# VectorE's order of work within an attention head: accumulators, row maxima, context

**Profiler page.** One profiled execution on the slowest core, in us unless ns is written; L12 is line 12 of the kernel. 1 busy time (PEld: TensorE's weight loads), 2 busy tenths in 40 slices (PEclk: granted clock), 3 DMA queues, 4 the chain that ended last, 5 costly groups with the idle time before them and its releaser, 6 DMA issues.

```text
span 3316.3 us, 44490 instructions
## 1 busy us (share of the span) xinstructions
PE 3050.4 (92%) x15376; PEld 1576.7 (48%) x15376; DVE 2023.9 (61%) x3474; ACT 993.4 (30%) x1782; POOL 699.5 (21%) x977
## 2 busy tenths in 40 slices
PE   3799999999999589999999999999999999999998
PEld 3456666656656334443444444444444444444444
DVE  7666676676675555555555656555555555665565
ACT  3465555555555311111111111111111111111112
POOL 3254444454444111101101201101101110210120
PEclk8899999999999899999999999999999999999999
DMA  3332332332334020100100000010010010010002
GB/s 127 96 102 84 89 106 80 96 97 82 102 88 129 13 89 0 38 1 0 38 1 0 21 18 0 0 39 1 0 38 0 0 38 1 0 38 1 0 0 89
DMA packets 93155, 144.74 MB, mean 44 GB/s; under 512 B 6352, under 2 KB 54480, under 8 KB 92880
## 3 DMA queue, kind: packets, MB, share of 16 engines
q1 hardware_dynamic: 93008, 142.64, 13.9%
HBM read 100.67 MB, written 41.94 MB: 43 GB/s over the span
## 4 chain that ended last, share of the span: by engine, by line
PE 58%; DVE 6%; issue 1%; DVEq 0%; ACT 0%; ACTq 0%
PE bank L74 20%; PE bank L76 19%; PE bank L75 19%; DVE mid_lo L1204 3%; DVE mid_hi L1202 2%; DVE mid L1199 1%; DVE x_all L1273 0%; PE bank L1162 0%; DVEq L1198 0%; DVEq L1088 0%; ACT yT L1189 0%; DVEq L1268 0%; DVE acc L1212 0%; DVEq L1273 0%; ACT silu_t L1174 0%
## 5 line engine op out<-in xcount | busy, mean ns | idle before, releaser
L1199 DVE SCALAR_TENSOR_TENSOR mid<-bank,mid_scale,silu_t 128x512 f32<-128x512 f32 x512 | 384.1, 750 | 847.9 <-PE bank L76 847.9
L1170 ACT ACTIVATE silu_t<-bank,g_unscale 128x512 f32<-128x512 f32 x512 | 352.1, 688 | 1776.7 <-PE bank L76 1776.7
L1204 DVE TENSOR_TENSOR mid_lo<-mid,mid_hi 128x512 f16<-128x512 f32 x512 | 444.5, 868 | 17.6
L741 DVE TENSOR_REDUCE row_max<-bank 128x1 f32<-128x128 f32 (+3 forms) x512 | 228.0, 485 | 311.2 <-PE bank L626 309.0
L74 PE MATMUL bank<-hT_hi,w_even 128*128 (+1 forms) x1024 | 394.8, 386 | 16.0 <-ACT silu_t L1174 8.2
L75 PE MATMUL bank<-hT_lo,w_even 128*128 (+1 forms) x1024 | 393.5, 384 | 0.0
L74 PE MATMUL bank<-hT_hi,w_odd 128*128 (+1 forms) x1024 | 393.2, 384 | 0.0
L75 PE MATMUL bank<-hT_lo,w_odd 128*128 (+1 forms) x1024 | 392.3, 383 | 0.0
L76 PE MATMUL bank<-hT_hi,w_even 128*128 (+1 forms) x1024 | 392.3, 383 | 0.0
L76 PE MATMUL bank<-hT_hi,w_odd 128*128 (+1 forms) x1024 | 391.9, 383 | 0.0
L655 PE MATMUL bank<-p,v 128*128 128x512 f32 (+3 forms) x1024 | 314.5, 451 | 12.9 <-POOL p L1014 12.9
(11 more groups left out here) (175 smaller groups left out, 4667.1 us busy)
## 6 DMA issues: line engine op xcount, KB each, us to landing
rows<-qk_split SPq DMA_DIRECT2D x64, 512.0 KB, 2.9
w_even<-rows SPq DMA_DIRECT2D x128, 256.0 KB, 4.4
w_even<-rows SPq DMA_DIRECT2D x128, 128.0 KB, 2.6
w_f<-wg SPq DMA_DIRECT2D x10, 1024.0 KB, 5.0
w_f<-wu SPq DMA_DIRECT2D x10, 1024.0 KB, 7.2
w_f<-wd SPq DMA_DIRECT2D x10, 1024.0 KB, 9.7
x_all<-x SPq DMA_DIRECT2D x8, 512.0 KB, 9.1
x_t<-x SPq DMA_DIRECT2D x8, 512.0 KB, 5.9
```

The source lines that it names most:

```text
L741: nc.vector.tensor_reduce(row_max[:, h % 2, qt:qt + 1], bank[qt % 2][:, 0:(qt + 1) * P], AX.X, ALU.max).then_inc(max_done, 1)
L1170: nc.scalar.activation(silu_t[:, j % 2], g_bank[j % 2][:], ACT.Silu, scale=g_unscale[:, p:p + 1]).then_inc(silu_done, 1)
L1199: nc.vector.scalar_tensor_tensor(mid32[:, j % 2], u_bank[j % 2][:], mid_scale[:, p:p + 1], silu_t[:, j % 2], ALU.mult, ALU.mult).then_inc( ...
L1204: nc.vector.tensor_tensor(mid_lo[:, j % 2], mid32[:, j % 2], mid_hi[:, j % 2], ALU.subtract).then_inc(mlo_done, 1)
```

**Timings so far.**

| | us |
|---|---|
| median of 3 runs | 3312.86 |
| lowest, highest | 3307.04, 3314.26 |
| the profiled execution: its time, its span | 3318.08, 3316.3 |

**Reference program.**

```python
def attn(x, wqkv, wo):                       # B=8, S=512, H=16, D=64
    q, k, v = split(einsum('bsh,hf->bsf', x, wqkv))
    q, k = rope(q), rope(k)
    logits = einsum('bqhd,bkhd->bhqk', q / sqrt(D), k) + causal
    probs = softmax(logits)
    return einsum('bhqk,bkhd->bqhd', probs, v).reshape(b, s, H * D) @ wo

def ffn(x, Wg, Wu, Wd):                      # 8 experts, 256 -> 1024 -> 256
    return sum(silu(x @ wg) * (x @ wu) @ wd for wg, wu, wd in zip(Wg, Wu, Wd))

sa, ca, ga, sb, cb, gb = modulation(c)       # ga, gb kept away from 0
x = x + ga * attn(layernorm(x) * (1 + ca) + sa, wqkv, wo)
x = x + gb * ffn(layernorm(x) * (1 + cb) + sb, Wg, Wu, Wd)
```

**Change tried.** In each head but the very last, VectorE no longer takes the first two row maxima of the next head before it empties the pair of projection banks; all four maxima follow behind that work, and the context stays last. No operation is added or removed, and the other engines' programs stay as they are.

```diff
--- before.py
+++ after.py
@@ -854,8 +854,6 @@
                         for h in range(H):
                             g = h // HG
                             more = not last or h + 1 < H
-                            if more:
-                                maxima(b, h + 1, (0, 1))
 
                             if h % HG == 0:
                                 if not first and g in (1, 2):
@@ -872,7 +870,7 @@
                             else:
                                 rotate(b, g + 2, K, turn(b, h - 1))
                             if more:
-                                maxima(b, h + 1, (2, 3))
+                                maxima(b, h + 1, range(TT))
                             if not first or h >= 1:
                                 finish_context(*before(b, h))
                                 split_context(*before(b, h))
```

**Effect.** The kernel needs nearly the same time, 0.5% more.

| | us |
|---|---|
| before, median of 5 runs | 3312.86 (3307.04 to 3314.5) |
| changed, median of 5 runs | 3327.58 (3325.64 to 3332.76) |
| ratio, 95% interval | 1.005 [1.0037, 1.0064] |
| changed, the profiled execution: time, span | 3327.58, 3325.8 |

The change makes the kernel 14.7 us slower. The forecast was 3306 us, with a range from 3299 to 3315 us.

What follows compares the result with a forecast made beforehand. TensorE was taken to bound attention where the change acts. Seven batches, each 1.4 us less at modulate and 0.3 us more before the transposes, give 7.7 us, counted as 7 us: 3306 us, range 3299 to 3315 us.

Steps and rivals of the forecast that it cites:

- The first maximum ends over 1 us ahead of TensorE, so these heads keep their time.: Ordinary heads: the first maximum ends at about 603.4 to 603.6, TensorE reads the third score tile at 604.74; no change.
- rival forecast of 3320 us: Slower side: TensorE waits more behind modulate, before the transposes and behind the statistics, 7 x 1.0 = 7 us; chance 0.10.
- The modulate head (head 12) would be 1.4 us shorter.: Head with modulate: first cast escapes GpSimd's subtraction, modulate ends near 588.4 not 590.7, value projection starts 1.4 us sooner.
- forecast gain of 7 us: Attention, seven batches: 1.4 us less at modulate, 0.3 us more before the transposes; 7.7 us, counted as 7 us.
- Before the transposes, 0.3 us later: Head before the transposes: rotation ends 0.6 us sooner, but score tiles need the later maxima, so transposes start 0.3 us later.
- in the head behind the statistics 0.4 us: Part of the slower side: VectorE comes late in this head, so TensorE waits 0.4 us more per batch.
- The experts' stage is untouched.: Experts' stage, behind attention: the change was to leave its time as it is.
- the cast still falls into GpSimd's subtraction: Slower side, modulate head: modulate ends as before and TensorE waits 0.3 us more there; slower had chance 0.10.

**Why the prediction was wrong.**

**The main cause.** The kernel became 14.7 us slower (ratio 1.005 [1.0037, 1.0064]) because in head 15, the last of a batch, the row maxima now come late, and TensorE's sequencer, which takes instructions in order and runs ahead of the array, has to wait for them before it can take the branch of its loop over batches. The branch back takes 3.3 to 4.1 us. Before, it ran while the array still worked through the context; now it begins only 0.9 us before the array runs dry, and the array idles 3.3 us at each of five loop ends, 16.5 us in all. Part of this is not net, since before it idled about 1.75 us at the same place (0.38 and 0.31 us for maxima, 1.06 us for the diagonal tiles in batch 3), so that some 7.7 us are added. At the sixth loop end, which isn't a branch back, heads 15 and 0 took 15.8 us in both kernels. The new order in head 15 alone gave 1.003 [1.0019, 1.004]; the changed kernel with the old order back in head 15 alone gave 1.0003 [0.9993, 1.0013]; and with two batches in the body of TensorE's loop, so that three of five branches vanish, the new order in head 15 cost 0.06%, which can't be told from nothing, and not 0.30%.

**"The first maximum ends over 1 us ahead of TensorE, so these heads keep their time."** This step of the prediction, that in the heads without a wait for VectorE nothing changes, failed for one head in 16. It compared the end of the maximum with the start of the matmul on the array: in batch 3 of the changed kernel the last score tile issued in head 15 started at 616.75 and the maximum that it waits for ended at 616.06, in time indeed. What came too late was the sequencer's passing of that wait, and the branch behind it. The prediction looked at no branch, and neither did its rival forecast of 3320 us. For the ordinary heads the step held: with the new order in all heads but 12 and 15 the ratio was 1.0007 [0.9998, 1.0016].

**The modulate head (head 12) would be 1.4 us shorter.** The sign was wrong, and with it the whole forecast gain of 7 us. Modulate was to start 0.7 us sooner; measured from the head's first exponential it started 0.1 to 0.5 us sooner. The first cast did get ahead of GpSimd's subtraction (0.43 us in place of 2.3). The step that failed is that nothing else would take its place: VectorE's next instruction, a subtraction with both inputs in SBUF, fell into GpSimd's 2.3 us and took 2.41 to 2.62 us in place of 0.71. The prediction let only the second cast wait for a part of it. So modulate ended 4.6 to 5.0 us behind the head's first exponential, against 5.1 to 5.2 us before, and not 3.0 us. In batch 3 the maximum and the score tiles behind it then put the projection 0.47 us later. In four of six batches the clock fell to half right there for 3.41 us, and the head was 2.0 to 2.1 us longer; in the other two it was 0.2 us longer.

**What head 12 is worth.** Less than it looks. Four heads of 2.1 us would be 8.5 us, but the new order in head 12 alone gave 1.0007 [0.9998, 1.0016], 2 to 3 us. In that kernel's trace the low clock behind head 12 is followed by full clock at the end of the batch, where it had fallen before. That the one brings the other is a reading and not shown: that end kept the full clock also where no low stretch followed the wait in head 12, in two batches of this trace and, with two batches in the loop body and the old order, at three of five ends. In the changed kernel the array idles 3.25 us at the end of the batch and the clock falls there too: batches 3 to 5 have three low stretches each where there were two, and attention has 63.7 us at half clock against 49.4 us, worth 7.1 us. That the two heads cost more together (0.50%) than the sum of each alone (0.37%) fits this, but the intervals of the three measurements don't settle it.

**Before the transposes, 0.3 us later, and in the head behind the statistics 0.4 us.** Too small to be told apart, or not there: with all heads but 12 and 15 in the new order the ratio was 1.0007 [0.9998, 1.0016], head 11 (the transposes) took 9.3 to 9.7 us against 9.5 to 9.7 before, and heads 9 and 10, around the statistics, took 7.20 us in batches 1 to 6 of both kernels.

**The experts' stage is untouched.** Right: between batch 1 and the end of attention the trace is 14.3 us longer, and behind it 2.9 us shorter.

**Range and chances.** The prediction gave 0.10 to slower, by the path that the cast still falls into GpSimd's subtraction. The kernel did become slower, but by another path. At each loop end the trace before had the branch of 3.3 to 3.8 us finished only 0.18 to 0.29 us before the next matmul started: a path without slack, which only a view of TensorE's sequencer shows.

**What to carry to other kernels.**

A semaphore wait holds up everything behind it in the sequencer's order, and with it a loop branch that used to run in the shadow of queued matmuls. Before moving the work that releases the last waits of a loop body, compare the time of the release with the start of the branch, and not with the start of the matmul that it guards. Where two engines contend, starting one instruction earlier may only hand the wait to the next, so follow the whole sequence through the other's span; and a longer head in a trace is worth only what the kernel's time says, since low stretches of TensorE's clock elsewhere can be missing in turn (49.4 us of them before, 35.3 us with the new order in head 12 alone).

**What the runs showed of the hardware.**

- The branch back of TensorE's loop took 3.27 to 3.88 us where it began some 3 us before the batch's last matmul started, and 3.86 to 4.12 us where it began 0.6 to 0.7 us before that. Not taken, it took 0.08 us. In the kernel before and in the changed one its start follows the end of the last maximum that is waited for by 0.14 to 0.18 us. Each branch back has one 16 KB transfer on the instruction queue inside it (0.88 to 1.13 us in these two), the one not taken has none.
- The branches back of the other engines' loops over the same batches took 0.05 to 0.07 us, and their sequencer's next instruction came 0.1 to 0.3 us behind. The 3.3 us are TensorE's alone here; the runs don't show why.
- Two batches in the loop body, with no other edit, gave 0.9989 [0.9979, 0.9999]. In that order the array idles 0.65 and 0.79 us behind the two branches back and 0.69 us at the ends without one, so the branch costs 0.1 us at most, so the reason is not shown. The trace has 36.0 us at half clock in attention, against 49.4 us.
- A head with a wait of 2.08 us was followed by 3.41 us at half clock, and in the kernel before the end of each looped batch, with two or three short waits of about 1.75 us in all, was too (3.41 us). With the new order in head 12 alone, the full clock was kept at all six ends, with the same waits; what decides between the two is not shown.
